# A new interleaving of the instruction streams of the global attention, eight cores

**Trace summary.** How to read it: one execution, slowest core, us unless ns; L and a number is a source line. 1 busy time by engine, 2 the same in 40 slices (tenths; PEclk the granted TensorE clock), 3 DMA queues, 4 the chain that set the end, 5 groups by cost and what they waited for, 6 DMA issues and landing times. The chain is left out here.

```text
span 476.8 us, 9477 instructions; the slowest of 8 cores (472.3 to 476.8 us)
## 1 busy us (share of the span) xinstructions
PE 421.4 (88%) x3032; PEld 261.9 (55%) x3032; DVE 338.4 (71%) x1193; ACT 314.8 (66%) x825; POOL 143.5 (30%) x133
## 2 busy tenths in 40 slices
PE   0999999999999999999998477869898999898766
PEld 0335445445445465545465255648676777777654
DVE  4267555666665655677752978888999999998741
ACT  1687667667767565757741356857988889897631
POOL 0000004000000000000000558777778787787300
PEclk9999999999999999999999568897999999999987
DMA  7102322112111011101100021020101202020010
GB/s 214 50 3 76 76 59 49 39 27 53 34 27 44 14 35 44 46 14 33 45 24 22 1 45 24 7 51 13 34 20 29 52 7 56 3 45 19 7 34 22
DMA packets 22017, 17.87 MB, mean 37 GB/s; under 512 B 11300, under 2 KB 16336, under 8 KB 21968
## 3 DMA queue, kind: packets, MB, share of 16 engines
q1 hardware_dynamic: 21968, 17.26, 14.2%
HBM read 11.94 MB, written 0.59 MB: 26 GB/s over the span
## 5 line engine op out<-in xcount | busy, mean ns | idle before, releaser
L409 ACT ACTIVATE prob<-biased,negmax 128x512 f32<-128x512 f32 x128 | 91.3, 714 | 46.2 <-DVE negmax L478 45.9
L478 DVE CUSTOM_DVE_ANT_0 biased<-sc_ps,dist 128x512 f32<-128x512 f32 x128 | 81.1, 687 | 36.3 <-PE sc_ps L238 36.3
L249 PEld LDWEIGHTS pt_ps<-ident,prob 128*128 128x128 f32 x512 | 57.0, 141 | 43.3 <-issue 22.3
L488 DVE COPY PT<-pt_ps 128x512 f32<-128x512 f32 x64 | 44.2, 691 | 49.8 <-PE pt_ps L249 49.8
L249 PE MATMUL pt_ps<-ident,prob 128*128 128x128 f32 x512 | 68.7, 277 | 1.3 <-ACT PT L417 1.3
L238 PE MATMUL sc_ps<-kT,qT 64*128 64x512 f32 x256 | 64.7, 617 | 0.0
L266 PE MATMUL o_ps<-PT,V 128*64 128x512 f32 x256 | 62.2, 605 | 0.0
L1187 ACT ACTIVATE w_prob<-w_biased,w_negmax 128x128 f32<-128x128 f32 x128 | 49.9, 397 | 16.1 <-DVE w_negmax L1297 16.1
L786 POOL MEMSET w_kT<- 128x512 f32 x1 | 0.5, 524 | 185.3 <-POOLq L170 185.3
L417 ACT ACTIVATE PT<-pt_ps 128x512 f32<-128x512 f32 x64 | 38.0, 594 | 22.2 <-PE pt_ps L249 22.1
L841 POOL TENSOR_TENSOR w_prob<-w_prob,w_rinv 128x512 f32<-128x512 f32 x32 | 36.3, 1133 | 41.4 <-DVE w_rinv L1306 41.4
(11 more groups left out here) (156 smaller groups left out, 875.6 us busy)
## 6 DMA issues: line engine op xcount, KB each, us to landing
Rs<-r_rows SPq DMA_DIRECT2D x32, 128.0 KB, 3.0
w_V_even<-w_V SPq DMA_DIRECT2D x28, 128.0 KB, 2.3
thirds<-in_L_ffn_wqkv_dram SPq DMA_DIRECT2D x6, 256.0 KB, 3.4
r_rows<-rinvT SPq DMA_DIRECT2D x64, 1.0 KB
l_rope<-in_c_rope_dram SPq DMA_DIRECT2D x2, 512.0 KB, 5.3
l_w<-in_L_ffn_w_dram SPq DMA_DIRECT2D x2, 341.0 KB
X<-in_x_dram SPq DMA_DIRECT2D x2, 256.0 KB, 3.8
wqkv<-in_L_attn_Wq_dram SPq DMA_DIRECT2D x1, 512.0 KB, 5.2
```

The lines of the kernel that those rows point to most:

```text
L249: ins = nc.tensor.transpose(pt_ps[:, h, q * P:(q + 1) * P], prob[:, g % 2, NT * h + q, k * P:(k + 1) * P], ident[:])
L409: nc.scalar.activation(prob[:, g % 2, i, :], biased[:, n % BIASED, :], ACT.Exp, bias=negmax[:, n:n + 1], scale=-1.0, accum_out=sums[:, g, ...
L478: nc.vector.tensor_tensor_reduce(out=biased[:, n % BIASED, :], in0=sc_ps[:, n % SC_BANKS, :], in1=dist[:, c:c + S], scale=slope(head), sca ...
L488: nc.vector.tensor_copy(PT[:, 1, n % PTN, :], pt_ps[:, 1, :]).then_inc(pt_copied[1], 1)
```

**Starting point.**

| | before |
|---|---|
| time, median of 3 runs | 479.92 us (478.89 to 480.62) |
| the profiled execution: time, span of its slowest core | 478.58 us, 476.8 us |
| PE busy | 421.4 us, 88% |
| DVE busy | 338.4 us, 71% |
| ACT busy | 314.8 us, 66% |
| window 100:140 us: PE, DVE, ACT busy | 40.00, 24.54, 28.96 us |
| granted TensorE clock in windows from 0 to 260 us | 1.00 |

**Reference program.**

```python
x = x + attn(layernorm(x))            # x: (16, 512, 128) f32
x = x + windowed_stack(layernorm(x))  # not touched

def attn(x):                          # 16 heads of 64
    xn = layer_norm(x, gamma, beta)
    q, k, v = heads(xn @ Wq), heads(xn @ Wk), heads(xn @ Wv)
    att = einsum('bhid,bhjd->bhij', q, k) / 8 + alibi_bias(S, 16)
    p = softmax(att, axis=-1)
    out = einsum('bhij,bhjd->bhid', p, v)
    return concat_heads(out) @ Wo
```

**Modification.** The three lists are written anew. A software pipeline with a loop variable `K` replaces the loop over `g`, and each step issues operations of up to three groups. On TensorE the pairs `scores, scores` and `mix, mix`, which stood side by side (8 matmul instructions each), are taken apart: a step has `mix(K-1,2)`, `turn(K,0)` of head 0, queries, `turn(K,0)` of head 1, `scores(K+1,2)`, `mix(K-1,3)`, values, `turn(K,1)`, `scores(K+1,3)`, keys, `mix(K,0)`, `turn(K,2)`, `scores(K+2,0)`, `mix(K,1)`, `scores(K+2,1)`, `turn(K,3)`. ScalarE and VectorE get matching lists. The helpers gain bounds so that the loop can start before group 0 and end behind group 15, `turn` takes the head as an argument, and the wait for the copied values moves into it. Which operations run, and on what data, stays as it was.

```diff
-            def turn(g, k):
-                for h in range(2):
-                    if k == 0:
-                        pe.wait_ge(exp_done, 8 * g + 7 + h)
-                    if NT * g + k >= 1:
-
-                        pe.wait_ge(pt_copied[h], NT * g + k)
-                    for q in range(NT):
-                        ins = nc.tensor.transpose(pt_ps[:, h, q * P:(q + 1) * P],
-                                                  prob[:, g % 2, NT * h + q, k * P:(k + 1) * P], ident[:])
-                    ins.then_inc(turned[h], 1)
+            def turn(g, k, h):
+                if not 0 <= g < G:
+                    return
+                if g == 0 and k == 0:
+                    pe.wait_ge(v_copied, NT)
+                if k == 0:
+                    pe.wait_ge(exp_done, 8 * g + 7 + h)
+                if NT * g + k >= 1:
+
+                    pe.wait_ge(pt_copied[h], NT * g + k)
+                for q in range(NT):
+                    ins = nc.tensor.transpose(pt_ps[:, h, q * P:(q + 1) * P],
+                                              prob[:, g % 2, NT * h + q, k * P:(k + 1) * P], ident[:])
+                ins.then_inc(turned[h], 1)
+
+            def next_scores(g, q):
+                if 1 <= g < G:
+                    scores(g, q)
...
-            for g in range(G):
-                scores(g + 1, 0)
-                scores(g + 1, 1)
-                mix(g - 1, 2)
-                mix(g - 1, 3)
-                if g == 0:
-                    pe.wait_ge(v_copied, NT)
-                turn(g, 0)
-                next_queries(g)
-                turn(g, 1)
-                next_values(g)
-                if g == G - 1:
-                    for p in range(5):
+            for K in range(-1, 17):
+                mix(K - 1, 2)
+                if K == G - 1:
+                    for p in range(6):
                         output_pair(p)
-
-                scores(g + 1, 2)
-                scores(g + 1, 3)
-                if g == G - 1:
-                    output_pair(5)
-                mix(g, 0)
-                mix(g, 1)
-                turn(g, 2)
-                next_keys(g)
-                if g == G - 1:
+                turn(K, 0, 0)
+                next_queries(K)
+                turn(K, 0, 1)
+                next_scores(K + 1, 2)
+                mix(K - 1, 3)
+                next_values(K)
+                turn(K, 1, 0)
+                turn(K, 1, 1)
+                next_scores(K + 1, 3)
+                next_keys(K)
+                mix(K, 0)
+                turn(K, 2, 0)
+                turn(K, 2, 1)
+                next_scores(K + 2, 0)
+                if K == G - 1:
                     output_pair(6)
-                turn(g, 3)
-                if g == 1:
-                    pe.wait_ge(k_copied, g + 3)
+                mix(K, 1)
+                next_scores(K + 2, 1)
+                if K == 1:
+                    pe.wait_ge(k_copied, 4)
                     turn_tokens(1)
-                if lump_slot(g) is not None:
-                    output_tokens(g)
-            mix(G - 1, 2)
-            mix(G - 1, 3)
+                output_tokens(K)
+                turn(K, 3, 0)
+                turn(K, 3, 1)
             output_pair(NPAIR - 1)
...
-            for g in range(G):
-                if g == 2:
+            for K in range(-2, 15):
+                take_even(K + 1, 1)
+                copy_next_keys(K + 1)
+                next_exponential(K + 2, 2, 0)
+                split_weights(K)
+                next_exponential(K + 2, 2, 1)
+                take_even(K + 1, 2)
+                next_exponential(K + 2, 3, 0)
+                take_even(K + 1, 3)
+                next_exponential(K + 2, 3, 1)
+                next_exponential(K + 3, 0, 0)
+                take_even(K + 2, 0)
+                if K + 2 == 2:
                     affine_tokens(1)
-                if 0 <= g - NPAIR - 1 < 6:
-                    side.split_high(act, g - NPAIR - 1)
-                for h in range(2):
-                    exponential(g + 1, 0, h)
-                exponential(g + 1, 1, 0)
-                take_even(g, 0)
-                exponential(g + 1, 1, 1)
-                copy_queries(g + 2, m_ps[:])
-                take_even(g, 1)
-
-                if value_slot(g) is not None:
-                    copy_values(value_slot(g), m_ps[:])
-                for h in range(2):
-                    exponential(g + 1, 2, h)
-                exponential(g + 1, 3, 0)
-                take_even(g, 2)
-                exponential(g + 1, 3, 1)
-                copy_keys(g + 2)
-                take_even(g, 3)
+                copy_next_queries(K + 2)
+                next_exponential(K + 3, 0, 1)
+                next_exponential(K + 3, 1, 0)
+                next_exponential(K + 3, 1, 1)
+                next_values(K + 2)
...
-            for g in range(G):
-                first = NT * (g - NPAIR - NT)
-                bias(g + 1, 0, 0)
-                if lump_slot(g - 1) is not None:
-                    add_out(0, g - 1 - NPAIR, m_ps[:, 0:D])
-                bias(g + 1, 0, 1)
-                bias(g + 1, 1, 0)
-                bias(g + 1, 1, 1)
-                scale_mixed(g - 1)
-                take_odd(g, 0)
-                invert(g)
-                stack_step(first)
-                stack_step(first + 1)
-                take_odd(g, 1)
-
-                for h in range(2):
-                    bias(g + 1, 2, h)
-                for h in range(2):
-                    bias(g + 1, 3, h)
-                if g == 0:
+            for K in range(-1, 16):
+                next_bias(K + 1, 3, 1)
+                next_bias(K + 2, 0, 0)
+                next_bias(K + 2, 0, 1)
+                add_tokens(K)
+                take_odd(K, 3)
+                stack_step(K, 3)
+                next_bias(K + 2, 1, 0)
+                split_weights(K - 1)
+                invert(K + 1)
+                next_bias(K + 2, 1, 1)
+                take_odd(K + 1, 0)
+                stack_step(K + 1, 0)
+                if K + 1 == 0:
                     normalise(1)
-                stack_step(first + 2)
-                take_odd(g, 2)
-                if 0 <= g - NPAIR - 1 < 6:
-                    side.split_low(dve, g - NPAIR - 1)
-                stack_step(first + 3)
-                take_odd(g, 3)
-            scale_mixed(G - 1)
+                next_bias(K + 2, 2, 0)
+                scale_mixed(K)
+                take_odd(K + 1, 1)
+                stack_step(K + 1, 1)
+                next_bias(K + 2, 2, 1)
+                next_bias(K + 2, 3, 0)
+                take_odd(K + 1, 2)
+                stack_step(K + 1, 2)
```

More of the change, by code:

```diff
@@ L239, in scores @@
                                      kT[ROWS[h], g % 2, :], start=True, stop=True).then_inc(score_done[h], 1)
-            def turn(g, k):
-                for h in range(2):
-                    if k == 0:
-                        pe.wait_ge(exp_done, 8 * g + 7 + h)
-                    if NT * g + k >= 1:
-                        pe.wait_ge(pt_copied[h], NT * g + k)
-                    for q in range(NT):
-                        ins = nc.tensor.transpose(pt_ps[:, h, q * P:(q + 1) * P],
-                                                  prob[:, g % 2, NT * h + q, k * P:(k + 1) * P], ident[:])
-                    ins.then_inc(turned[h], 1)
+            def turn(g, k, h):
[14 more added lines that the diff above has]
+                    scores(g, q)
             def mix(g, k):
-                if g < 0:
+                if not 0 <= g < G:
                     return
@@ L270, in next_queries @@
             def next_queries(g):
-                if g + 2 >= G:
+                if not 0 <= g < G - 2:
                     return
+                pe.wait_ge(k_copied, g + 2)
                 if g == 2:
@@ L298, in output_tokens @@
                 q = lump_slot(g)
+                if q is None:
+                    return
                 pe.wait_ge(k_copied, g + 3)
@@ L410, in exponential, with next_exponential, copy_next_queries, copy_next_keys @@
                                      scale=-1.0, accum_out=sums[:, g, i:i + 1]).then_inc(exp_done, 1)
+            def next_exponential(g, q, h):
+                if 1 <= g < G:
+                    exponential(g, q, h)
+            def copy_next_queries(g):
+                if 0 <= g < G - 2:
+                    copy_queries(g + 2, m_ps[:])
+            def copy_next_keys(g):
+                if 0 <= g < G - 2:
+                    copy_keys(g + 2)
+            def next_values(g):
+                if value_slot(g) is not None:
+                    copy_values(value_slot(g), m_ps[:])
+            def split_weights(g):
+                if 0 <= g - NPAIR - 1 < 6:
+                    side.split_high(act, g - NPAIR - 1)
             def take_even(g, k):
+                if not 0 <= g < G:
+                    return
                 n = NT * g + k
@@ L481, in bias, with next_bias, split_weights, add_tokens @@
```

(14 more changed lines are left out.)

**Predicted.** The prediction took TensorE to bound the global attention; 0.70 us for lone blocks and about 0.1 us for turns made 0.8 us for each of about 15 groups, 12 us, giving 492 us, between 484 and 499 us.

**Outcome.** The kernel now needs 3.3% more time.

The kernel after takes 495.56 us (median of 4 runs, 494.35 to 496.08), against 479.55 us of the kernel before in the same comparison: ratio 1.0326, 95% interval 1.0292 to 1.036, so 16.0 us slower. Its profiled execution has a span of 492.5 us on its slowest core; the spans of before were 472.3 to 476.8 us, those of after are 488.0 to 492.5 us.

What follows compares the result with a forecast made beforehand.

Steps and rivals of the forecast that it cites:

- What bounds the kernel: Global attention: TensorE's gapless matmuls set the 14.11 us group period; VectorE and ScalarE have slack, so reordering them buys little.
- The price of a lone block: TensorE's scores and mix: each run pays 0.20 or about 0.15 us once; four more runs add 0.70 us per group.
- The price of the other neighbours: Turns followed by scores take 0.96 us, by a projection 0.93 us; three or four instead of one add about 0.1 us.
- No new waits: Steady part: no wait removed, none necessarily added; each copy has over 1 us of other TensorE work before its bank's reuse.
- The way to the other side: Group distances hide short PSUM or probability waits; finer interleaving returns 0.5 us per group, about 472 us; faster: chance 0.12.

**Why the prediction was right, and the term that it sized too small.**

**What bounds the kernel: right.** It was said that TensorE's matmuls follow one another without a gap and that a better order for the other engines buys little. The period of a group is the sum of TensorE's own distances in both kernels, 14.11 us before and 15.20 us after. Times about 15 groups, 1.09 us make 16 us; on one core the loop took 247.34 us instead of 231.68 us, 15.66 us more, of the 16.0 us by which the kernel got slower (479.55 to 495.56 us).

**The main cause of the slowdown** is the number of changes between matmuls that use 64 rows of the array (scores), 64 columns (mix) and all of it (turns, projections). The old order has 6 of them per group, the new one 13:

| kernel | changes per group | period, us | time, us | ratio to before (95% interval) |
|---|---|---|---|---|
| old order, mix on the whole array | 4 | 13.91 | 475.18 | 0.994 (0.9911 to 0.997) |
| before | 6 | 14.11 | 479.55 | |
| new order, mix on the whole array | 8 | 14.48 | 485.67 | 1.0144 (1.0112 to 1.0177) |
| old order, scores and mix alternated | 10 | 14.82 | 489.23 | 1.0231 (1.0205 to 1.0257) |
| new order with two swaps | 11 | 14.93 | 490.50 | 1.0227 (1.0179 to 1.0276) |
| after | 13 | 15.20 | 495.56 | 1.0326 (1.0292 to 1.036) |

The ratios are to the kernel before in the same comparison, where it took 479.55, 478.42 or 478.74 us. The period rises with the count from row to row, whichever lists ScalarE and VectorE ran: 1.29 us over 9 changes, 0.14 us for each on average. Alternating two scores and two mix blocks in the old order, a matter of two swaps, cost 10.8 us by itself. Making mix a whole-array matmul, with order and semaphores unchanged, took 0.72 us off the period of the new order and 0.20 us off that of the old one, and the gap between the orders fell from 16.0 to 10.5 us. Short blocks are not the cause by themselves: a turn of 4 instructions between blocks of its own form took 0.43 us, half of the 0.87 us of one with 8.

The Trainium skill, in "TensorEngine Tiling (Array Packing)", Key Properties, says that changing the tiling mode, not just the tile, drains TensorE. The traces agree with it: a projection between two turns, all of one mode, took 0.86 us, and one in front of a block of another mode took 1.06 us. The first weight load of a 64-column mix block behind the keys started only together with its first matmul (145.93 us for both); when mix was made a whole-array matmul, the load at the same place started 0.43 us ahead of it (125.03 against 125.46 us).

**The price of a lone block: right.** The prediction took it from one lone block of scores in the prologue (1.06 us, against 1.92 us for two side by side) and put four more runs per group at 0.70 us. Alternating the blocks in the old order added 0.71 us per group, and scores and mix together went from 7.57 to 8.28 us in the new order, 0.71 us.

**The price of the other neighbours: too small.** The prediction allowed about 0.1 us per group for turns that now stand in front of scores, and counted only those. Turns took 0.28 us more (3.76 to 4.04 us) and projections 0.10 us more (2.78 to 2.88 us): 0.38 us in all. What it had not counted are the keys, which now stand between scores and mix and went from 0.86 to 1.06 us (the values, no longer in front of scores, went from 1.06 to 0.96 us), and that a turn with a half-array block on both sides takes 1.02 us, not the 0.96 us of one between a projection and scores. The 0.28 us by which 0.38 us exceeds the allowed 0.1 us, times 15 groups, is 4 us, about the gap between the 492 us that was predicted and the 495.56 us measured, which lies within the range of 484 to 499 us.

**No new waits: right in the steady part, not at the start.** The prediction found no wait that the new order takes away or adds in the steady part, and there is none. At the start there is one: TensorE idles for 1.40 us before the queries of group 2. Those read the tokens of the second sequence, whose copy by ScalarE ends at 62.29 us, 0.11 us before the queries start at 62.40 us; in the old order the copy ended at 54.81 us and the queries started only at 58.64 us. The trace puts no name to this gap, but the kernel has that wait just there. The old order had gaps that the new one does not have: 0.53 and 0.18 us in its first group and three of 0.25 us near its end, 1.46 us in all. That the two nearly cancel is luck, since the sum had neither.

**The way to the other side did not come up.** It was that the measured distances hide short waits which a finer interleaving removes. In the steady part they do not: lone blocks cost 1.06 and 1.01 us under the old lists of ScalarE and VectorE as under the new ones.

What the new lists of ScalarE and VectorE are worth alone stays open. Put under TensorE's old list they made the kernel 71.6 us slower than before (550.03 against 478.42 us), with idle times of 2.6 us on TensorE, by the trace for a copy of ScalarE. That shows that the three lists depend on each other, and nothing on their worth in either kernel.

**What to carry to other kernels.**

Count the changes of tile shape in TensorE's order, and keep matmuls of one shape side by side: here each change cost about 0.14 us on average, and 7 more in each group of 14 us made the kernel 3.3% slower, as TensorE bounds its attention. A finer interleaving pays only where the engine really waits; look at the distances between the starts of matmuls in a stretch where the other engines have slack, since distances that come out equal everywhere point to a price and not to a wait. Before costing a new neighbour, find the same pair of shapes somewhere in the old trace, a prologue included, and cost the block ahead of the change as well as the one behind it.

**What the runs showed of the hardware.**

- TensorE was "busy" for 40.00 of 40 us in the same window of both kernels, yet one of them got through a group in 14.11 us and the other in 15.20 us. The Trainium skill, in "Trainium Kernel Development and Optimization", Performance Expectations, calls matmul busy time a bad metric for how close a kernel is to roofline, because matmuls are pipelined; this pair of traces agrees.
- The cost of a change was not one number. A lone scores block took 1.06 us and a lone mix block 1.01 us, where a second scores block beside the first added 0.86 us. A turn of 8 instructions took 0.87 us between whole-array blocks, 0.93 us between a mix block and a projection, 0.96 us between a projection and scores, and 1.02 us with half-array blocks on both sides. Joining two scores blocks gave back 0.20 us, moving the keys in front of a scores block only some 0.06 us, though each took away one change.
- With TensorE's old list under the new lists of the others, TensorE was busy for 79 to 87% of the windows from 21 to 220 us, and the mean granted clock there was 0.91 to 0.96; in the window from 220 to 260 us it was busy for 79% and the clock was 1.00. In the kernels before and after, the clock was 1.00, the 2.4 GHz level, in every window up to 260 us.
